# Weight sums held back, attention tiles rectified in one run, a flag read earlier, and four short products of zeros at the start

**Trace summary.** How to read it: one execution, slowest core, us unless ns; L and a number is a source line. 1 busy time by engine, 2 the same in 40 slices (tenths; PEclk the granted TensorE clock), 3 DMA queues, 4 the chain that set the end, 5 groups by cost and what they waited for, 6 DMA issues and landing times.

```text
span 251.6 us, 2998 instructions; the slowest of 8 cores (249.6 to 251.6 us)
## 1 busy us (share of the span) xinstructions
PE 241.2 (96%) x1076; PEld 198.1 (79%) x1076; DVE 172.5 (69%) x265; ACT 114.5 (46%) x198; POOL 59.8 (24%) x77
## 2 busy tenths in 40 slices
PE   3999999999999899999998989999999999999994
PEld 1788888888888688888786868888888888888883
DVE  3556794767948899993289888988988799113111
ACT  3556363742344515263256297767567577000000
POOL 0209002115000000000996000658769300000000
PEclk9999999999999999999999999999999999999999
DMA  5999998989990000000000000000000790004121
GB/s 166 306 362 371 274 275 256 299 208 234 322 331 35 5 3 0 0 3 1 8 0 3 0 3 0 1 0 0 3 0 0 192 305 7 0 3 167 42 83 42
DMA packets 9944, 27.11 MB, mean 108 GB/s; under 512 B 816, under 2 KB 1072, under 8 KB 9920
## 3 DMA queue, kind: packets, MB, share of 16 engines
q0 software_dynamic: 4512, 13.18, 18.5%
q1 hardware_dynamic: 5408, 13.63, 16.8%
HBM read 24.71 MB, written 2.10 MB: 107 GB/s over the span
## 4 chain that ended last, share of the span: by engine, by line
PE 89%; DVE 3%; ACT 3%; issue 2%; DMA 1%; DVEq 0%; SPq 0%; ACTq 0%
PE banks L1169 7%; PE banks L1170 7%; PE acc L1015 6%; PE acc L1017 6%; PE acc L1016 6%; PE banks L1017 6%; PE banks L1015 6%; PE banks L1016 6%; PE acc L1169 6%; PE acc L1170 5%; PE acc L1238 4%; PE acc L1237 4%; PE banks L1238 4%; PE banks L1237 4%; PE banks L1063 2%; PE banks L1110 2%
## 5 line engine op out<-in xcount | busy, mean ns | idle before, releaser
L415 POOL TENSOR_TENSOR staged<-turned 128x512 f32<-128x512 f32 x4 | 5.0, 1280 | 59.1 <-DVE turned L658 59.1
L1238 PE MATMUL banks<-gate_up,value_hidden 128*128 128x512 f32 x48 | 18.7, 389 | 0.0
L878 DVE SCALAR_TENSOR_TENSOR rows<-acc,small,rows 128x512 f32<-128x512 f32 (+1 forms) x5 | 3.1, 642 | 18.1 <-PE acc L1238 18.1
L687 DVE TENSOR_REDUCE small<-gate_up 128x1 f32<-128x1536 f32 x8 | 13.8, 1742 | 0.0
L463 ACT ACTIVATE key_query<-staged 128x512 fp32r<-128x512 f32 x8 | 4.9, 632 | 19.2 <-PE acc L1017 14.0
L1015 PE MATMUL acc<-shared,key_query 128*128 128x512 f32 x32 | 13.0, 406 | 0.6 <-issue 0.6
L1169 PE MATMUL acc<-turned,gate_up 128*128 128x512 f32 x32 | 12.7, 396 | 1.0 <-ACT mask_rows L561 1.0
L467 ACT ACTIVATE turned<-banks 128x512 fp32r<-128x512 f32 x12 | 6.5, 596 | 14.4 <-PE banks L1063 14.4
L1015 PE MATMUL acc<-value_hidden,key_query 128*128 128x512 f32 x32 | 12.6, 395 | 0.0
L1017 PE MATMUL acc<-shared,key_query 128*128 128x512 f32 x32 | 12.5, 391 | 0.0
L1016 PE MATMUL acc<-shared,key_query 128*128 128x512 f32 x32 | 12.5, 390 | 0.0
(11 more groups left out here) (188 smaller groups left out, 712.3 us busy)
## 6 DMA issues: line engine op xcount, KB each, us to landing
mask_rows<-mask_t_dram SPq DMA_DIRECT2D x4, 1024.0 KB, 9.3
gate_up<-wu_t_dram POOLq DMA_DIRECT2D x4, 768.0 KB, 12.5
ffn_down<-wd_t_dram POOLq DMA_DIRECT2D x3, 1024.0 KB, 8.8
gate_up<-wg_t_dram POOLq DMA_DIRECT2D x4, 768.0 KB, 10.5
gate_up<-wd_t_dram POOLq DMA_DIRECT2D x4, 768.0 KB, 10.5
rows<-second_in_dram SPq DMA_DIRECT2D x4, 512.0 KB, 8.0
rows<-x_dram SPq DMA_DIRECT2D x8, 256.0 KB, 12.7
out_dram<-rows SPq DMA_DIRECT2D x7, 256.0 KB, 2.1
```

What stands on the lines that cost most here:

```text
L415: pool.tensor_tensor(z0[:, i, :], z_hi[:, i, :].bitcast(f32), z_lo[:, i, :].bitcast(f32), ALU.add).then_inc(z0_ready, 1)
L687: nc.vector.tensor_reduce(weight_max[:, DOWN_LOADS + i:DOWN_LOADS + i + 1], gate_up_piece(gate_up_order[i])[1].bitcast(f32), AX.X, ALU.max ...
L1238: last = mm(tile[:, :], hid_lo(b, c)[:, cols], down_again[c], start=False, stop=(c == HC - 1))
```

**Timings so far.**

| | before |
|---|---|
| median of 3 runs | 253.76 us |
| profiled execution: time, span of the slowest core | 253.4 us, 251.6 us |
| PE busy | 241.2 us, 96% |
| DVE busy | 172.5 us, 69% |
| ACT busy | 114.5 us, 46% |
| POOL (GpSimd) busy | 59.8 us, 24% |
| share of PE in the chain that ended last | 89% |
| granted TensorE clock of the cores | 0.998 to 1.0 |

**Task.**

```python
qp = relu(layernorm(x) @ Wq + bq); kp = relu(ctx @ Wk + bk); vp = relu(ctx @ Wv + bv)
scores = relu(qp @ kp.T)
x = x + tanh(g_xattn) * relu((scores / sqrt(512) + mask) @ vp)
z = layernorm(x)
h = silu(z @ (wg/127).T) * (z @ (wu/127).T)
x = x + tanh(g_ffn) * (h @ (wd/127).T)
```

**Change tried.**

`weight_sums` on GpSimd waits until the last tile of the second unit is normalised. ScalarE does all four `attended(1, j)` in a row and `keep_first(0)` after them. `turn_z3` comes two products earlier, and VectorE takes `half_hidden(2)` and `half_hidden(3)` later, between and after the sums. TensorE reads the mask flag into its register between the second and the third query product. After the warm-up products TensorE does four more products of zeros, 256 columns each, once the first key weights have landed.

```diff
--- before.py
+++ after.py
@@ -39,6 +39,7 @@
     MASK_T = KT // MASK_LOADS
     MASK_SLOTS = 3
     WARM_UP = 2
+    FILL = 4
     DOWN_LOADS = 3
     DOWN_C = HC // DOWN_LOADS
     HB = HC // 2
@@ -62,7 +63,7 @@
 
 
     HALF_PAIRS = [(0, 1), (2, 3), (4, 5)]
-    TURN_Z3_AFTER = ("p", 2, 2, 1)
+    TURN_Z3_AFTER = ("p", 1, 3, 1)
     STEPS = [(k, w) for k in (6, 7, 5, 4, 3) for w in range(2)]
     half_pieces = [[("p", k, c, w) for k in (1, 2) for c in pair for w in range(2)] for pair in HALF_PAIRS]
     block_pieces = [[("p", k, c, w) for k, w in STEPS] for c in range(HB)]
@@ -431,6 +432,7 @@
                     pool.tensor_tensor(s4[w], a12[w], s2[w].bitcast(f32), ALU.subtract).then_inc(sums_ready, 1)
 
             pool.wait_ge(down_checked, DOWN_LOADS)
+            pool.wait_ge(z_ready, 4 * TILES)
             for c in range(HB):
                 weight_sums(c)
 
@@ -583,15 +585,10 @@
                     act.wait_ge(corner_full, 3 * (c % HB) + (3 if c < HB else 1))
                 nc.scalar.activation(hid_hi(b, c), hidden(b, c), copy).then_inc(hid_hi_done[b], 1)
 
-            attended(1, 0)
-            attended(1, 1)
+            for j in range(TILES):
+                attended(1, j)
             act.wait_ge(down_checked, DOWN_LOADS)
-            act.wait_ge(first_product, 1)
-            nc.scalar.activation(kept_first(0, 0), half_tile(0, 0), copy).then_inc(first_kept, 1)
-            attended(1, 2)
-            act.wait_ge(first_product, 2)
-            nc.scalar.activation(kept_first(1, 0), half_tile(0, 1), copy).then_inc(first_kept, 1)
-            attended(1, 3)
+            keep_first(0)
             keep_first(1)
             square_root(3)
             half_gate(0)
@@ -950,18 +947,18 @@
                 normalise(3, 3)
                 half_hidden(0)
                 half_hidden(1)
-                parts(half_pieces[1][:6])
-                half_hidden(2)
+                parts(half_pieces[1][:4])
                 dve.wait_ge(z3_turned, TILES)
                 dve.wait_ge(z0_ready, DC)
                 for i in range(2):
                     turned_sum(by_tile(t1[:, i, :]), z1[:, i], by_tile(z0[:, i, :]), 0)
-                parts(half_pieces[1][6:])
-                half_hidden(3)
+                parts(half_pieces[1][4:])
+                half_hidden(2)
                 for i in range(2):
                     turned_sum(by_tile(t2[:, i, :]), z1[:, 2 + i], by_tile(t1[:, i, :]), i + 1)
                 for i in range(2):
                     turned_sum(t3[:, i, :], t2[:, i, :], z0[:, i, :], i + 3)
+                half_hidden(3)
                 dve.wait_ge(turned_hi_done, 2)
                 for i in range(2):
                     nc.vector.tensor_tensor(by_tile(b22_lo[:, i, :]), z1[:, 2 + i], by_tile(b22_hi[:, i, :].bitcast(f32)), ALU.subtract) \
@@ -1101,6 +1098,10 @@
             for n in range(WARM_UP):
                 mm(acc[n % TILES][:, :], turned[:, NT:NT + P], turned[:, 0:NT], start=True, stop=True)
 
+            pe.wait_ge(wk_ctx_loaded[0], 16)
+            for n in range(FILL):
+                mm(acc[n % TILES][:, 0:NT // 2], turned[:, NT:NT + P], turned[:, 0:NT // 2], start=True, stop=True)
+
             def first_tiles(c, n, dsts, hi, lo):
                 tiles = [(dst, slice(t * P, (t + 1) * P)) for t, dst in enumerate(dsts)]
                 pe.wait_ge(first_hi, first_hi_count(n))
@@ -1136,8 +1137,12 @@
             meet(KT - 1)
             pe.wait_ge(split_done, ready_count(("z", 0, TILES - 1)))
             pe.wait_ge(wq_split, DC)
-            for e in range(DC):
-                query(0, e)
+            query(0, 0)
+            query(0, 1)
+            pe.wait_ge(flag_set, 1)
+            mask_flag = pe.value_load(general[0][0:1, 0:1], min_val=0, max_val=1)
+            query(0, 2)
+            query(0, 3)
 
             def attention(masked):
                 attend(0, masked)
@@ -1147,8 +1152,7 @@
                 turn_flags(1, ("weight flag",))
                 attend(1, masked)
 
-            pe.wait_ge(flag_set, 1)
-            with pe.If(pe.value_load(general[0][0:1, 0:1], min_val=0, max_val=1) == 1):
+            with pe.If(mask_flag == 1):
                 attention(True)
             with pe.Else():
                 attention(False)
```

**After the run.** New time over old: 0.9915, so faster.

The changed kernel takes 251.67 us (median of 6 runs, 250.82 to 252.24) against 253.55 us for the one before (6 runs, 253.28 to 254.42). The ratio is 0.9915, with a 95% interval of 0.9886 to 0.9943: 2.2 us faster by the ratio, 1.9 by the medians. Run again it gave 251.69 us (6 runs) and a ratio of 0.9925 (0.9905 to 0.9945).

The account below looks back on a forecast made before the run. TensorE was taken to bound the kernel, busy 241.2 of 251.6 us. Gains of 1.25 + 1.0 + 0.3 + 0.6 = 3.15 us, less 0.25 for new waits, gave 250.9 us, range 249.8 to 252.4.

Parts of the forecast that it names:

- The first wait: In the halves, TensorE's 1.25 us wait before the twelve turning transposes goes, as held sums end the normalisations 4.6 us sooner.
- The other part of the reason: In the halves, rectifying in one run starts the chain about 1.5 us sooner, helping remove the 1.25 us wait.
- The second wait: In the halves, TensorE's 1.0 us wait for ScalarE's kept first products goes, as earlier turning brings sums forward 2 to 3 us.
- Size of the two: Waits in the halves: 1.25 us plus 1.0 us given back, with 0.25 us taken off for small new waits there.
- The rival: End of the halves: weight sums stretch VectorE's turned-tile sums, TensorE waits some 3 us more, kernel 254.5 us; chance of slower 0.03.
- The flag read ahead: At the branch, 0.6 us of issue; reading the flag ahead hides perhaps half, as the branch remains: 0.3 us.
- The zero products: At the start, about 0.9 us of them fit the 2.72 us gap and bring the upper clock forward: 0.6 us, within 0 to 1.7.
- A reading: At the start, 16 products fill 6 us, later 37 fill 8: 0.38 against 0.22 us each, slow pace being 1.2 GHz.

**Why the prediction held in its range, and which of its steps failed.**

The main cause of the measured gain is the hold of GpSimd's weight sums behind VectorE's normalisations. Before, the first of four normalisations took 5.16 us where the three others took 0.54 (core 4), and it ended 0.3 us after the last of the weight sums that GpSimd did back to back beside it (134.82 + 1.42 = 136.24 against 131.36 + 5.16 = 136.52). The source view of the normalisations and GpSimd's last pair of sums in the kernel before:

```profile
L723 DVE TENSOR_SCALAR raw<-rows,moments x4: 535/535/5161, 131.4 to 137.4; 128x512 f32<-128x512 f32 x4
```

```profile
134.82 1.42 POOL L431 TENSOR_TENSOR ffn_down<-gate_up,ffn_down 128x256 fp32r<-128x256 f32 x2
```

With the hold as the only edit all four took 1.92 us on every core, the stage of the halves (from their first product to the first product of the next blocks, median of eight cores) fell from 26.43 to 24.99 us, and the kernel went from 253.61 to 252.54 us (ratio 0.997, 0.9949 to 0.9991). With all edits the stage took 24.71 us. The Trainium skill, on the page "SBUF — State Buffer", section "Who interferes with whom", says that VectorE and GpSimd share a pair of ports under an exclusive lock, which the first to issue holds for its whole instruction while the other is blocked. The trace agrees in kind but not in length: the block lasted over a whole run of GpSimd instructions (5.16 us here, and 7.22 us in the kernel with the orders changed and no hold, where one of them takes 0.73), and the measurement decides.

- **The first wait (1.25 us ahead of the turning products) would go, because the held sums let the normalisations end sooner.** It did, on all eight cores, and that reason was right. The other part of the reason, that rectifying in one run starts the chain 1.5 us sooner, was worth nothing where the block stood: with rectification, turning and half products reordered but the sums not held, the normalisations started 2.5 us sooner within the stage on core 0 and ended only 0.3 us sooner, as their end hangs on GpSimd's last sum.
- **The second wait (1.0 us, for the first products that ScalarE keeps) would go with the earlier turning.** It did. With the hold alone it stayed at 1.0 us on all eight cores, and with the reordering alone it was gone on all eight. The reordering needs the hold: without it the stage took 26.5 to 28.4 us on the six cores of the profile that met the block, 23.69 on the two that didn't, and the kernel was 0.5 us slower (254.08 against 253.61): the slowest core of each of ten executions took 251.4 to 253.4 us, and in four of the ten the granted clock of one or two cores fell as well. The hold doesn't need the reordering: it gives 1.44 of the stage's 1.72 us alone.
- **Size of the two: 2.25 us forecast, 0.25 taken off for new waits.** Both terms were too small. Without any wait the stage takes 23.69 us (seen when the weight sums of the second block were held longer too), so the old waits cost 26.43 - 23.69 = 2.74 us, more than the 2.25 us of idle time in the list. The new wait returns 24.71 - 23.69 = 1.02 us of that, four times what was taken off. Net 1.72 where 2.0 was forecast, so part of the agreement is luck: two errors of 0.5 and 0.8 us of opposite sign.
- **The rival (the sums stretch VectorE's sums of turned tiles, as they stretched the normalisations) was named for the far side, at 3 us.** It came true, in small: the sum whose two inputs both lie in SBUF took 2.15 instead of 0.68 us, and TensorE waited 0.7 us. Sums with one input in PSUM weren't touched, and only one pair with both inputs in SBUF ran while GpSimd did; it cost 1.0 us and not 3. It should have stood in the sum with a price, not only as the way to the far side. Its own sum is also off: 3 us on top of the forecast 250.9 make 253.9 us, not 254.5.
- **The flag read ahead: 0.3 us forecast, as the branch would keep half of its 0.6 us of idle time. This term was too small.** It gave 0.61: the stage of the first queries fell from 11.49 to 10.88 us, and it is 10.88 in all four profiles with the earlier read and 11.38 to 11.52 in the four without it. So the branch that remains costs nothing here; whether the time went into the read of the value or into the semaphore wait ahead of it wasn't separated.
- **The zero products: 0.6 us forecast, by an earlier rise of the clock. This step failed.** The rise didn't come measurably sooner: its median over eight cores was 8.6, 9.4, 9.7 and 10.9 us in the four profiles with zero products, 9.5, 9.7, 10.0 and 10.5 in the four without. Added alone to the kernel before they gave 0.3 us (ratio 0.999, 0.9975 to 1.0006). With the zero products left out, the changed kernel took 251.15 us against 251.69 with them, and its mean core 248.13 against 248.06. The forecast also took the gap that they fill from one core. The gap ends when the second piece of data has landed and is rounded, and that varies among cores (first product at 4.67 to 7.10 us in the changed kernel). Where it is late the gap opens again behind the zero products, for 2.0 us on the core that ended last, whose clock rose at 11.9 us. Why zero products in the gap don't bring the rise forward stays open. The Trainium skill says on the page "TensorE: Matmul & The Clock Gate", section "What's actually happening", that the number of slow products at a start varies from run to run of the same kernel; this agrees with two profiles of the changed kernel, in which the rise came 2.1 to 5.8 us behind the first product; on core 3 it was 3.1 us in one and 5.8 in the other.
- **A reading:** the pace of the slow products was taken as 0.38 us from 16 in a stretch of 6 us, which also counts those that only reach into it. Their starts lie 0.43 us apart, against 0.23 later. The sum doesn't use it.

The measured terms are 0.6 (flag) + 1.7 (halves) + 0 to 0.3 (zero products) = 2.3 to 2.6 us. The times gave 1.9 to 2.2. The forecast of 2.9 us was too high mainly by the zero products' 0.6; the flag's 0.3 too little and the halves' 0.3 too much cancel out, which is luck.

**What to carry to other kernels.**

Look at the least and most of a group of instructions, not at its mean: four normalisations at a mean of 1.63 us were one of 5.16 and three of 0.54, which is a wait in disguise that ended when another engine went idle. Here such a wait wasn't shortened by starting sooner, but by moving the other engine's run, and a place where VectorE's sums have an input in PSUM cost nothing (0.68 us beside GpSimd's sums as without them). On eight cores a change that speeds up most of them but leaves some to chance (here the reordering without the hold: the mean core 1.0 us faster, the kernel 0.5 us slower) can make the kernel slower, so judge such a change by the slowest core.

**What the runs showed of the hardware that was not expected.**

- A VectorE instruction with SBUF operands was not slowed in proportion beside GpSimd but held over many of its instructions: 5.16 us in the kernel before and 7.22 us with the reordering and no hold, in both cases until 0.3 us after GpSimd's last sum ended. On 3 of 24 cores profiled without the hold the engines took turns instead, at most 1.13 us each for VectorE. What decides between the two wasn't found.
- With the reordering and no hold, two waits of TensorE of 1.33 and 1.25 us, with 0.6 us of products between them, went with a fall of the granted clock to 0.50 during the second one on one core; on another, with 1.44 and 1.25 us, it fell as the second one ended, while a core with 1.74 and 1.25 us kept 1.00.
- The list of waits prices a stop of TensorE too low: the 0.7 us wait cost 1.0 us in the length of its stage, and a 0.24 us wait made most of a loss of 0.6. The rows around the first, in the changed kernel on core 4, show where the rest goes:

```profile
141.92 0.39 PE L1174 MATMUL acc<-turned,gate_up 128*128 128x512 f32 x1
143.01 0.50 PE L1173 MATMUL acc<-turned,gate_up 128*128 128x512 f32 x1 [0.70 <-DVE whole_hidden L881]
143.35 0.40 PE L1174 MATMUL acc<-turned,gate_up 128*128 128x512 f32 x1
```

Products without a wait start 0.23 us apart, though each is listed with 0.39 us, so the idle time is counted from 0.16 us too late: the starts around the wait lie 1.09 us apart, 0.86 more than the usual 0.23. The product after the wait is followed 0.34 us later, 0.11 more than usual. Together that is the 1.0 us.
